# Self attention of a perceiver block: a 64x64 weight matrix for each head and batch in place of running sums of key-value products

### What does this kernel compute?

```python
q = jnp.tanh(jnp.einsum('btd,idh->btih', y, W_Q)) * (PI / 4)      # h is 1 wide
k = jnp.tanh(jnp.einsum('btd,idh->btih', y, W_K)) * (PI / 4)
V = jnp.einsum('btd,idh->btih', y, W_V)
cos_KV = jnp.cumsum(jnp.cos(k) * V, axis=1)
sin_KV = jnp.cumsum(jnp.sin(k) * V, axis=1)
heads = jnp.cos(q) * cos_KV + jnp.sin(q) * sin_KV
denom = jnp.cos(q) * jnp.cumsum(jnp.cos(k), 1) + jnp.sin(q) * jnp.cumsum(jnp.sin(k), 1) + COS_EPS
return jnp.einsum('dhi,btih->btd', W_O, heads / denom)
```

### What was edited?

The running sums of products go. Per tile of two batches, the cosines and sines of k, put apart by batch with the 0/1 mask `own`, are turned to `kT_own` (rows: batch, cos or sin, head), and those of q over the denominator are turned and folded to 64 columns. VectorE spreads q over the heads with the 0/1 selector `head_of`, so that one matmul of 64 contracted rows gives the 64x64 weights of eight heads and two batches in one bank; VectorE multiplies by the triangle while it reads them out. The weights multiply the values, which ScalarE now copies out of PSUM unscaled. `headsT` comes straight out of PSUM, and the heads lie in it in another order, so `aWO` is turned by matmuls on a strided slice, 64 columns at a time; two of its four groups now come after the value products. The small tiles `own`, `fold` and `tri_fold` are made at the start on GpSimd.

```diff
 # GpSimd, at the start
+            link(pool.memset(own[:], 0.0))
+            link(pool.memset(own[0:L, 0:1], 1.0))
+            link(pool.memset(own[L:P, 1:2], 1.0))
+            pool.tensor_tensor(fold[:], ident[:, 0:L], ident[:, L:P], ALU.add)
+            link(pool.tensor_tensor(tri_fold[:], tri[:, 0:L], tri[:, L:P], ALU.add))
 # TensorE
             turn_z(0, 0)
-            pe.wait_ge(ld_awo, 16)
-            for g in range(JT // 2):
+            def turn_wo(g, to):
                 for j in range(2):
                     for d in range(DT):
-                        last = pe.transpose(bank[2 + g][:, (j * DT + d) * P:(j * DT + d + 1) * P],
-                                            aWO[:, d, (2 * g + j) * P:(2 * g + j + 1) * P], ident[:])
+                        for side in range(2):
+                            i = 2 * (2 * g + j) + side
+                            last = pe.matmul(bank[to][side * DH:(side + 1) * DH, (j * DT + d) * P:(j * DT + d + 1) * P],
+                                             aWO[:, d, :].rearrange("p (h i) -> p i h", i=NH)[:, i, :], ident[:], start=True, stop=True)
                 last.then_inc(wo_done, 1)
+            pe.wait_ge(ld_awo, 16)
+            turn_wo(0, 4)
+            turn_wo(1, 5)
...
-            self_values(0, 1, 1).then_inc(av_done, 1)
+            self_values(0, 1, 1).then_inc(av_done, 1)
+            self_values(1, 0, 0)
+            self_values(1, 0, 1).then_inc(av_done, 1)
+            self_values(1, 1, 0)
...
+            key_sums()
+            turn_own(k_own, k_own_ready, bank[6][:, 0:P], ident[:], kt_done)
+            self_values(1, 1, 1).then_inc(av_done, 1)
+            for g in range(2, JT // 2):
+                pe.wait_ge(v_read, 2 + g - 1)
+                turn_wo(g, g)
+            turn_own(q_own, q_own_ready, bank[7][:, 384:384 + L], fold[:], qt_done)
+            pe.wait_ge(kt_read, 1)
             pe.wait_ge(wo_evac, 2)
             for n in range(2):
-                for d in range(DT):
-                    last = self_values(1, n, d)
-            last.then_inc(av_done, 1)
-            key_sums()
+                pe.wait_ge(q_spread_ready, n + 1)
+                for tt in range(TT):
+                    at = slice(tt * L, (tt + 1) * L)
+                    pe.matmul(bank[(4, 0)[n] + tt][:], kT_own[at, :],
+                              q_spread[at, n * NH // 2:(n + 1) * NH // 2, :].rearrange("p i t -> p (i t)"),
+                              start=True, stop=True).then_inc(weights_done, 1)
+            def heads(tt, n):
+                pe.wait_ge(weights_ready, 2 * tt + n + 1)
+                for hp in range(n * HP // 2, (n + 1) * HP // 2):
+                    for b in range(2):
+                        for j in range(2):
+                            i = 2 * hp + j
+                            last = pe.matmul(bank[2 + 2 * tt + b][j * DH:(j + 1) * DH, hp * L:(hp + 1) * L],
+                                             values[b * L:(b + 1) * L, tt, i * DH:(i + 1) * DH], weights[b * L:(b + 1) * L, tt, i, :],
+                                             start=True, stop=True)
+                return last
             pe.wait_ge(wo_evac, 4)
-            running(0, 0, (4, 5)); running(0, 1, (0, 1)); turn_cq(0); turn_cq(1)
-            running(1, 0, (2, 3)); running(1, 1, (4, 5))
+            heads(0, 0)
+            heads(0, 1).then_inc(heads_done, 1)
+            heads(1, 0)
+            heads(1, 1).then_inc(heads_done, 1)
 # ScalarE: read_self_values(tt, n) is new (four copies of 128x512), kT_own in place of cqT,
 # and of each tile the first batch's half of headsT
+                act.activation(headsT[:, :, tt * P:tt * P + L], bank[2 + 2 * tt][:].rearrange("p (j t) -> p j t", j=JT),
+                               ACT.Copy).then_inc(heads_act, 1)
 # VectorE
-            key_values(0)
+            for tt in range(TT):
+                ins = dve.tensor_tensor(k_own[:, tt, :, :, :], trig[:, :, tt, NH:2 * NH][:, None, :, :].broadcast_to([P, 2, 2, NH]),
+                                        own[:, :, None, None].broadcast_to([P, 2, 2, NH]), ALU.mult)
+            dve.tensor_reduce(head_of[:], ident[:].rearrange("p (a i) -> p i a", i=NH), AX.X, ALU.add)
             # (the denominator and its reciprocal as before)
-            key_values(1)
+            # drec_own, then q_own for each tile, as k_own
+            dve.wait_ge(qt_done, 1)
+            for n in range(2):
+                half = slice(n * NH // 2, (n + 1) * NH // 2)
+                dve.tensor_tensor(q_spread[:, half, :], bank[7][:, 384:384 + L][:, None, :].broadcast_to([P, NH // 2, L]),
+                                  head_of[:, half, None].broadcast_to([P, NH // 2, L]), ALU.mult).then_inc(q_spread_ready, 1)
+            for tt in range(TT):
                 for n in range(2):
-                    ... (four head_part products and the sum of each tile)
+                    half = slice(n * NH // 2, (n + 1) * NH // 2)
+                    dve.wait_ge(weights_done, 2 * n + tt + 1)
+                    dve.tensor_tensor(weights[:, tt, half, :], bank[(4, 0)[n] + tt][:].rearrange("p (i t) -> p i t", t=L),
+                                      tri_fold[:, None, :].broadcast_to([P, NH // 2, L]), ALU.mult).then_inc(weights_ready, 1)
+            for tt in range(TT):
+                dve.wait_ge(heads_done, tt + 1)
+                dve.tensor_copy(headsT[:, :, tt * P + L:(tt + 1) * P], bank[3 + 2 * tt][:].rearrange("p (j t) -> p j t", j=JT)).then_inc(heads_dve, 1)
```

More of the change, by code:

```diff
@@ L169, in perceiver_block @@
         tri = sb("tri", [P, P])
+        own = sb("own", [P, 2])
+        fold = sb("fold", [P, L])
+        tri_fold = sb("tri_fold", [P, L])
         places = sb("places", [P, P])
@@ L295, in perceiver_block @@
         drec = sb("drec", [P, TT, NH])
-        cqr = sb("cqr", [P, TT, 2, P])
-        cqT = sb("cqT", [P, TT, 2, P])
+        head_of = sb("head_of", [P, NH])
+        drec_own = sb("drec_own", [P, TT, 2, NH])
+        k_own = sb("k_own", [P, TT, 2, 2, NH])
+        q_own = sb("q_own", [P, TT, 2, 2, NH])
+        kT_own = sb("kT_own", [P, P])
         xa = sb("xa", [P, TT, D])
@@ L330, in perceiver_block @@
             sb = sb_in(before)
-            kv = sb("kv", [P, TT, 2, INNER])
+            values = sb("values", [P, TT, INNER])
+            weights = sb("weights", [P, TT, NH, L])
+            q_spread = sb("q_spread", [P, NH, L])
             woT = sb("woT", [P, JT, D])
-            hcos = sb("hcos", [P, JT, TOK])
             headsT = sb("headsT", [P, JT, TOK])
@@ L377, in perceiver_block @@
         wo_done, wo_evac, aqk_done, av_done = sem("wo_done"), sem("wo_evac"), sem("aqk_done"), sem("av_done")
-        tanh_ready, trig_ready, kv_ready, ksum_done = sem("tanh_ready"), sem("trig_ready"), sem("kv_ready"), sem("ksum_done")
-        csum_done, cqr_ready, cqt_done = sem("csum_done"), sem("cqr_ready"), sem("cqt_done")
-        cqt_evac, head_mul, heads_ready = sem("cqt_evac"), sem("head_mul"), sem("heads_ready")
+        tanh_ready, trig_ready, v_read, ksum_done = sem("tanh_ready"), sem("trig_ready"), sem("v_read"), sem("ksum_done")
+        fold_ready, k_own_ready, q_own_ready = sem("fold_ready"), sem("k_own_ready"), sem("q_own_ready")
+        kt_done, kt_read, qt_done, q_spread_ready = sem("kt_done"), sem("kt_read"), sem("qt_done"), sem("q_spread_ready")
+        weights_done, weights_ready = sem("weights_done"), sem("weights_ready")
+        heads_done, heads_act, heads_dve = sem("heads_done"), sem("heads_act"), sem("heads_dve")
         ao_done, xa_ready, resid_ready = sem("ao_done"), sem("xa_ready"), sem("resid_ready")
@@ L471, in _ @@
             load_first(0, 0)
-            sp.wait_ge(csum_done, 2 * TT)
+            sp.wait_ge(heads_done, TT)
             load_second(0, 0)
@@ L943, in _ @@
             for d in range(DT):
-                self_values(0, 0, d)
+                last = self_values(0, 0, d)
+            last.then_inc(av_done, 1)
             turn_z(0, 1)
@@ L961, in key_sums, with turn_own @@
                 last.then_inc(ksum_done, 1)
-            self_values(0, 1, 1).then_inc(av_done, 1)
+            def turn_own(of, ready, to, by, done):
+                pe.wait_ge(ready, 1)
+                for tt in range(TT):
+                    last = pe.matmul(to[tt * L:(tt + 1) * L, :], of[:, tt, :, :, :].rearrange("p b c i -> p (b c i)"), by,
+                                     start=True, stop=True)
+                last.then_inc(done, 1)
+            key_sums()
+            turn_own(k_own, k_own_ready, bank[6][:, 0:P], ident[:], kt_done)
@@ L970, in _ @@
-            pe.wait_ge(wo_evac, 4)
[L972 to L994, removed]
+                pe.wait_ge(q_spread_ready, n + 1)
[4 more added lines that the diff above has]
+                              start=True, stop=True).then_inc(weights_done, 1)
@@ L995, in _ @@
+            pe.wait_ge(wo_evac, 4)
+            pe.wait_ge(v_read, 4)
+            heads(0, 0)
+            heads(0, 1).then_inc(heads_done, 1)
```

(50 more changed lines are left out.)

### Where does the old version spend its time?

One profiled execution on the slowest core, in us unless ns is written; L12 is line 12 of the kernel. 1 busy time (PEld: TensorE's weight loads), 2 busy tenths in 40 slices (PEclk: granted clock), 3 DMA queues, 4 the chain that ended last, 5 costly groups with the idle time before them and its releaser, 6 DMA issues.

```text
span 252.5 us, 5204 instructions
## 1 busy us (share of the span) xinstructions
PE 240.8 (95%) x1954; PEld 207.3 (82%) x1954; DVE 139.0 (55%) x371; ACT 108.6 (43%) x247; POOL 58.5 (23%) x88
## 2 busy tenths in 40 slices
PE   6999999999999999999789599999999999999994
PEld 5989876787887787778555597999999999999992
DVE  3497655546444454653137995222447865776551
ACT  1358741343232323250050103576646657766760
POOL 2447545333443333333030001511000000000000
PEclk9999999999999999999999999999999999999999
DMA  5975000000000000049251413360055869766401
GB/s 155 337 263 180 0 1 3 3 0 3 0 3 0 4 0 3 0 106 293 114 169 8 160 32 134 122 213 1 3 169 174 281 224 314 215 246 221 154 4 44
DMA packets 20862, 27.50 MB, mean 109 GB/s; under 512 B 5464, under 2 KB 16480, under 8 KB 20832
## 3 DMA queue, kind: packets, MB, share of 16 engines
q1 hardware_dynamic: 20624, 27.02, 32.5%
q10 hardware_dynamic: 208, 0.09, 0.1%
HBM read 26.84 MB, written 0.26 MB: 107 GB/s over the span
## 4 chain that ended last, share of the span: by engine, by line
PE 88%; DVE 6%; issue 3%; DMA 1%; ACTq 0%; POOL 0%; DVEq 0%; ACT 0%
PE bank L702 12%; PE bank L711 11%; PE bank L1068 10%; PE bank L1118 8%; PE bank L740 5%; PE bank L761 5%; PE bank L726 4%; PE bank L1011 3%; PE bank L1038 3%; DVE kv L1726 3%; PE bank L1000 3%; PE bank L1018 3%; PE bank L1045 3%; PE bank L652 3%; PE bank L1099 3%
## 5 line engine op out<-in xcount | busy, mean ns | idle before, releaser
L564 POOL TENSOR_SCALAR p_sb<-p_sb,rrec 128x320 f32<-128x320 f32 x32 | 34.4, 1087 | 51.9 <-DVE rrec L1557 51.9
L1246 ACT ACTIVATE p_sb<-s_sb,nmax_s 128x320 f32<-128x320 f32 x32 | 17.7, 555 | 39.9 <-DVE nmax_s L1543 39.9
L1068 PE MATMUL bank<-xg,eW 128*128 128x128 f32 x224 | 26.3, 275 | 0.0
L1068 PEld LDWEIGHTS bank<-xg,eW 128*128 128x128 f32 x224 | 25.6, 192 | 0.3 <-DVE spread L1822 0.3
L1402 ACT ACTIVATE hT<-bank,vec_cols 128x128 f32<-128x128 f32 x56 | 18.4, 364 | 14.7 <-PE bank L1068 13.1
L1568 DVE COPY v_ctx<-bank 128x512 f32<-128x512 f32 x16 | 11.1, 692 | 22.8 <-PE bank L711 22.8
L1543 DVE CUSTOM_DVE_ANT_0 s_sb<-bank,neg_mask 128x320 f32<-128x320 f32 x32 | 14.4, 489 | 10.4 <-PE bank L726 10.3
L1842 DVE TENSOR_TENSOR eW_low<-eW,eW_high 128x2048 fp32r<-128x2048 f32 x7 | 16.0, 2292 | 6.0 <-ACT eW_high L1410 5.5
L1550 DVE COPY pT<-bank 128x384 f32<-128x384 f32 x32 | 16.3, 551 | 3.1 <-PE bank L740 3.1
L702 PE MATMUL bank<-xT_high,Wk_high 128*128 128x256 f32 x80 | 17.7, 302 | 0.0
L740 PEld LDWEIGHTS bank<-ident,p_sb 128*128 128x128 f32 x96 | 10.3, 140 | 7.5 <-issue 7.4
(11 more groups left out here) (219 smaller groups left out, 495.9 us busy)
## 6 DMA issues: line engine op xcount, KB each, us to landing
eW<-in_L_ffn_W SPq DMA_DIRECT2D x16, 1024.0 KB, 5.3
aW<-in_L_attn_W SPq DMA_DIRECT2D x2, 1024.0 KB, 6.9
Wq<-in_L_xattn_Wq SPq DMA_DIRECT2D x2, 512.0 KB, 6.3
Wk<-in_L_xattn_Wkv SPq DMA_DIRECT2D x2, 512.0 KB, 7.3
keys<-in_ctx SPq DMA_DIRECT2D x4, 256.0 KB, 3.3
Wv<-in_L_xattn_Wkv SPq DMA_DIRECT2D x1, 1024.0 KB, 6.9
Wout<-in_L_xattn_Wout SPq DMA_DIRECT2D x1, 1024.0 KB, 7.0
aWV<-in_L_attn_W_V SPq DMA_DIRECT2D x2, 512.0 KB, 4.7
```

The costliest lines, as they stand in the source:

```text
L564: pool.tensor_scalar(here, here, rrec[:, j:j + 1], None, ALU.mult).then_inc(p_scaled, 1)
L1068: last = pe.matmul(bank[f % 4][:, 0:tokens], eW1[k][:, d, f * P:(f + 1) * P], tokens_in[:, d, :], start=(d == 0), stop=(d == DT - 1))
L1246: act.activation(p_sb[:, b % 2, j, data_cols(b)], s_sb[:, j, :], ACT.Exp, bias=nmax_s[:, j:j + 1], scale=-1.0, accum_out=rsum[:, n:n + 1]) ...
```

### How fast was the old version?

| | |
|---|---|
| median of 3 runs | 252.15 us (250.3 to 254.04) |
| the profiled execution's own time | 254.22 us |
| span of the profiled execution | 252.5 us |
| TensorE matmul busy | 240.8 us (95%) |
| VectorE busy | 139.0 us (55%) |
| ScalarE busy | 108.6 us (43%) |
| GpSimd busy | 58.5 us (23%) |

### What happened to the run time?

Run time went down by 1.2%.

The changed kernel took 249.27 us (median of 20 executions, 248.06 to 251.81), the kernel before 252.42 us in the same comparison. The ratio is 0.988, 95% interval 0.986 to 0.991: about 2.95 us faster (0.0117 of 252.4 us). The medians are 3.15 us apart; the ratio leaves out executions more than 1.5% above the fastest of their kernel.

The account below looks back on a forecast made before the run. No one engine bounds the stretch; it is a 13.0 us chain, 11.0 us of it VectorE's `kv` and the last running sums. About 11.2 us replaces it, +1.1 us is lost ahead: net about -0.7 us, 251.4 us (248.8 to 253.8).

Parts of the forecast that it names:

- The stretch behind the polynomials: From the end of the sine and cosine polynomials to the output product: about 11.2 us in place of 13.0 us.
- q is turned 5.5 us after the polynomials: TensorE's value products, key sums, turned k and two groups of `aWO` put the turned q some 5.5 us after the polynomials.
- the second half of the turning of the output weights: Two groups of `aWO` after the value products, 16 passes each: about 1.15 to 1.75 us a group.
- The key sums and the turned k: On TensorE after the polynomials, before the last value product: about 1.1 us.
- Spread 0.7 us: One spread on VectorE after q is turned, 0.7 us by the 680 ns row.
- 1.5 to 2.6 us until the second masked read: Three of four 512-column weight matmuls before the second product can start, at about 0.86 us each: 1.5 to 2.6 us.
- reads 2.0 us and the last heads 0.6 to 1.1 us: End of the chain: three masked reads of 0.68 us, 2.0 us, then the last quarter of the heads, 0.6 to 1.1 us.
- Ahead of the polynomials the turning costs 1.1 us: Two `aWO` groups cost 2.3 to 3.5 us where all four cost 1.75 us, delaying the q and k product: +1.1 us.
- The strongest way to the other side: No overlap in 64-wide passes and weight matmuls: 32 passes cost 3.5 us in both places, chain 1.4 us later, 253.6 us.

### Why was the prediction right, and what it missed?

I forecast 251.4 us within 248.8 to 253.8 us, a stretch shorter by 0.7 us through VectorE's products leaving the path; measured were 249.27 us against 252.42 us, ratio 0.988 (0.986 to 0.991). The direction and the mechanism of the shorter stretch held, but the forecast gain is a quarter of the measured one. The time lies 0.5 us above the lower end of the range, and with a part in it that the forecast had no term for; that it lies inside owes something to luck.

The main cause of the measured gain is that VectorE's products of keys and values no longer hold up TensorE. They were two rounds of 3.6 and 3.5 us on the path. Taking them off it acts twice:

- **The stretch is shorter.** From its first transpose to the MLP it takes 27.49 us in place of 29.64 us. With half of VectorE's products left out of the kernel before, and TensorE's work unchanged, the output product began 19.64 us after the first transpose in place of 22.03 us; the changed kernel has 19.64 us too (to a hundredth by chance). TensorE's busy time in the stretch is the same before and after, 26.4 and 26.2 us, and only its idle time fell, from 3.2 to 1.3 us.
- **The clock stays up.** Before, TensorE waited 2.8 us for the second round, and in 44 of 65 executions the mean granted clock was 0.993 or less, with a median of 253.05 us against 251.02 us of the rest. Of the changed kernel 1 of 20 had that. Filling the wait with 16 useless matmuls alone made the kernel before 1.6 us faster (ratio 0.9935, 0 of 12 executions with a low clock); putting a wait of 2.9 us into the changed kernel brought the low clock back in 7 of 10.

The two together account for the gain: among executions at full clock the medians are 251.02 and 249.26 us, 1.8 us apart (2.15 us in the single traces). For the clock, 44/65 of the 2.03 us between the medians is 1.4 us on average, an estimate. That makes 3.1 us against the 3.15 us between the two kernels' medians. By the ratio, which leaves the longest executions out, the gain is 2.95 us, which leaves 1.2 us for the clock. The Trainium skill's page "TensorE: Matmul & The Clock Gate", section "Part 1: The HAM clock gate", says that the array's clock has two states, 1.2 and 2.4 GHz, set by how busy it has been; the traces agree: right behind such a wait, in a kernel that differs from the one before by five small GpSimd operations alone, the granted clock was 0.50 and then 1.00 again, and 32 passes took 5.42 us where they take 3.84 us at full clock.

Point by point:

- *The stretch behind the polynomials is a chain of 13.0 us with 11.0 us of `kv` and running sums in it, which all go, and becomes 11.2 us.* Right in kind: they are gone, and it is 10.0 us now.
- *q is turned 5.5 us after the polynomials.* 4.6 us. The mis-sized term is the second half of the turning of the output weights: it took 2.06 us (I had 2.3 to 3.5 us), since 64-wide passes that alternate between the sides run at 0.065 us each. The key sums and the turned k took 0.7 us, where I had 1.1 us.
- *Spread 0.7 us; 1.5 to 2.6 us until the second masked read; reads 2.0 us and the last heads 0.6 to 1.1 us.* Measured 0.70, 2.15 and 2.61 us (the reads and the last heads together, where I had 2.6 to 3.1). The sums are right, the second not by its path: I had three reads of VectorE and the last quarter of the heads on it, the trace has one read (0.68 us) and the last three quarters of the heads (1.89 us). The eight passes for the weights took 2.0 us and not the 3.4 us of eight passes of 0.43 us one after the other.
- *Ahead of the polynomials the turning costs 1.1 us.* 0.55 us: the q and k product begins 5.57 us after the first transpose, before 5.02 us. Again the pass of 0.065 us: the first two groups took 2.1 us, where I had 2.3 to 3.5 us.
- *The strongest way to the other side: nothing runs side by side, and the chain ends 1.4 us later than before.* That was the right risk: with the heads' products and the turning both ordered so that neighbours use the same part of TensorE, the kernel took 252.46 us, ratio 1.002, and at full clock 252.35 us against 251.02 us of the kernel before. That this is near 1.4 us is chance: I had it from turnings of 3.5 us each and from the matmuls for the weights, and it came from turnings of 2.8 us each and from heads' products of 4.94 us in place of 2.65 us, which that rival did not have.
- **The step that failed is the one that isn't there.** The sum of the forecast had no term for the clock. It names neither the clock, which stands at 1.00 in the one trace of before, nor the 2.8 us wait of TensorE in that trace. The term was worth 1.4 us on average, twice the forecast gain. The range of the three times before, 250.3 to 254.0 us, was a hint that I read as noise: executions with a low and with a full clock have medians 2 us apart. Other things spread the times too: the profiled execution of the kernel before had full clock throughout and took 254.22 us.

What stays open is the 0.4 us between the stretch in the traces (2.15 us) and the medians at full clock (1.8 us), which single traces can't settle; in how many executions the low clock follows the wait for the second round and not another wait; and why VectorE stands between 2.9 and 5.6 us before the layer norm in different executions of the same code.

### What carries over to other kernels?

A wait of TensorE can cost more than it is long: look in the runs' mean clocks, and not only in one trace, whether executions fall into two levels, and try to fill the wait: 16 useless matmuls were worth 1.6 us here. In a stretch where another engine is busy 98% of the time, the gain comes from what leaves the chain of waits less what takes its place, not from TensorE's busy time, which here stayed the same, and not from all that the other engine loses either: VectorE lost 8.6 us of work, and the stretch 2.15 us. When products are cut to 64 rows or columns, order them so that neighbours use different parts of the array; the same 128 passes took 2.65 us or 4.94 us.

### What did the runs show of the hardware?

- One and the same program, whose TensorE waits 2.8 us in this stretch, had a low clock in most but not all executions (44 of 65). With the wait cut to 1.1 us it was 0 of 12. Two traces show where the clock fell, to 0.50: right behind a wait of 2.79 us for `kv`, and 1.3 us behind the end of one of 2.80 us for the layer norm; a third has a wait of 2.79 us and full clock all through.
- 64x64 passes of 64 columns took 0.021 us each where each pair of passes used another quarter than the pair before it, and 0.039 us in runs of eight on one quarter. For 128x64 passes of 128 columns it was 0.065 and 0.087 us. The second pair is only a factor of 1.3 apart: also runs of eight on one side don't go as slowly as the 0.109 us of a 128x128 transpose pass.
- VectorE's gap ahead of the layer norm, 2.9 to 5.6 us in traces of kernels with the same VectorE code up to there, moves the whole span; two single spans should not be subtracted.
